# Order of ScalarE's evictions, first loads, rank-one rows, the x ring, end buffers and the gated product in an eight-core gated block with two window-attention layers

### What does this kernel compute?

```python
xn = layernorm(x)                                  # x: 8 x 2048 x 1024
# s: gated hidden layer
n  = layernorm(xn) * ln_g + ln_b
v, gate = split(silu(n @ W_hidden + b_hidden), 2)  # 2048 wide each
qk = silu(n @ W_qk + b_qk)                         # 2048 wide
q, k = qk * gamma[0] + beta[0], qk * gamma[1] + beta[1]
attn = softmax(q.T @ k / 2048, axis=-1)            # 2048 x 2048, over channels
s  = (v * sum(attn, axis=-1) * gate) @ W_out + b_out + xn
# g: two layers of window attention and a gelu-gated FFN
y = xn
for l in range(2):
    q, k, v = split(shift(y) @ wqkv[l], 3)         # 8 heads of 64
    q, k = rotary_xpos(l2norm(q) * q_scale[l], l2norm(k) * k_scale[l])
    y = y + local_attention(q, k, v, window=512) @ wo[l]
    a, b = split((layernorm(shift(y)) * lg[l] + lb[l]) @ w1[l] + b1[l], 2)
    y = y + (a * gelu(b)) @ w2[l] + b2[l]          # 2730 wide
out = x + s * silu(y)
```

### What does the change do?

ScalarE evicts HT of the next tile ahead of that tile's AT blocks. Layer 0's wqkv is loaded in its v, q and k parts, in batches of four blocks with at most two batches under way, after two x tiles; W_qk's loads come after the table product. Rows 0, 8 and 15 of the similarity get their rank-one terms on VectorE. The x tiles of the W_out stage are loaded by SyncE into a ring of three. `s` and `x` of the end have seven slots each, of which three are loaded before the last W1 unit is done, and layer 1's FFN is grouped as 7, 7 and 8 blocks. The gated product is one VectorE instruction that multiplies by RS too, and W_out is no longer scaled. The diff, cut to its core:

```diff
@@ -19,9 +19,11 @@
 WIN = 512
 HID, HIDP = 2730, 2816
 KH = HIDP // 128
-GROUPS = ((0, 8), (8, 15), (15, 22))
+GROUPS = (((0, 8), (8, 15), (15, 22)), ((0, 7), (7, 14), (14, 22)))
 EPS = 1e-5
 SUM_STEPS = (7, 8, 10, 11, 12)
+Z_DVE = (0, 8, 15)
+Z_POOL = tuple(d for d in range(16) if d not in Z_DVE)
 NEG = -1e30
 
 
...
@@ -307,11 +309,12 @@
         self.WOUT = [at("WOUTa", [128, 11, 512], BF16, 191), at("WOUTb", [128, 5, 512], BF16, 106)]
         self.VGT = at("VGT", [128, 2, 16, 128], BF16, 0)
         self.XBS = at("XBS", [128, 2, 512], F32, 184)
-        self.XR = at("XR", [128, 512], F32, 188)
+        self.XR = at("XR", [128, 3, 512], F32, 88)
         self.SO = at("SO", [128, 2, 512], F32, 180)
 
-        self.FS = at("FS", [128, 3, D], F32, 128)
-        self.FX = at("FX", [128, 3, D], F32, 140)
+        pos = (160, 168, 176, 128, 136, 144, 152)
+        self.FS = [at(f"FS{i}", [128, D], F32, p) for i, p in enumerate(pos)]
+        self.FX = [at(f"FX{i}", [128, D], F32, p + 4) for i, p in enumerate(pos)]
         self.PS = nc.alloc_psum_tensor("PS", [128, 8, 512], F32)
 
     def bank(self, b):
@@ -435,19 +438,30 @@
 
     def pool_proj(self, pool):
         h, sem = self.h, self.sem
-        for k in range(DT):
-            pool.dma_start(out=self.WQKV[0][:, k, :], in_=h["wqkv"][0][k * 128:(k + 1) * 128, :]
-                           ).then_inc(sem["wqkv_in"], 16)
+        for t in range(2):
+            pool.wait_ge(sem[f"x_in{t}"], 16)
+        for n, (p, k) in enumerate((p, k) for p in (2, 0, 1) for k in range(DT)):
+            batch = n // 4
+            part = sem["wqkv_a" if batch % 2 == 0 else "wqkv_b"]
+            if n % 4 == 0 and batch >= 2:
+                pool.wait_ge(part, 64 * (batch // 2))
+            pool.dma_start(out=self.WQKV[0][:, k, p * 512:(p + 1) * 512],
+                           in_=h["wqkv"][0][k * 128:(k + 1) * 128, p * 512:(p + 1) * 512]
+                           ).then_inc(part, 16)
         pool.dma_start(out=self.BQR[:], in_=h["bqk_row"][:]).then_inc(sem["bq_in"], 16)
-        for k in range(DT):
-            pool.dma_start(out=self.WQK[0][:, k, :],
-                           in_=h["W_qk"][k * 128:(k + 1) * 128, 0:1024]
-                           ).then_inc(sem["wqk_in"], 16)
         pool.wait_ge(sem["rot_in"], 32)
         pool.tensor_tensor(self.TAB[:].rearrange("p t f d -> p t (f d)"),
                            self.TAB[:].rearrange("p t f d -> p t (f d)"),
                            self.SQ[0][:, 0:256].unsqueeze(1).to_broadcast([128, NT, 256]),
                            op=ALU.mult).then_inc(sem["tab_done"], 1)
+        for k in range(DT):
+            if k == 0:
+                pool.wait_ge(sem["wqkv_a"], 192)
+            if k == 4:
+                pool.wait_ge(sem["wqk_in"], 64)
+            pool.dma_start(out=self.WQK[0][:, k, :],
+                           in_=h["W_qk"][k * 128:(k + 1) * 128, 0:1024]
+                           ).then_inc(sem["wqk_in"], 16)
         for t in range(NT):
             if t >= 3:
                 self.pool_qsum(pool, t - 3, 0)
@@ -505,8 +519,6 @@
             if t >= lag:
                 self.pe_qk_half(pe, 0, t - lag)
             if t < NT:
-                if t == 0:
-                    pe.wait_ge(sem["wqkv_in"], 16 * DT)
                 self.pe_qkv(pe, 0, t)
             if 1 <= t <= NT:
                 self.pe_qk_t(pe, 0, t - 1)
@@ -531,6 +543,9 @@
         for p in (2, 0, 1):
             if T >= 1 and p == 0:
                 pe.wait_ge(sem["qn_done"], T)
+            if T == 0:
+                pe.wait_ge(sem["wqkv_a"], 64 * (1 + (2, 0, 1).index(p)))
+                pe.wait_ge(sem["wqkv_b"], 64 * (1 + (2, 0, 1).index(p)))
             for k in range(DT):
                 mm = pe.matmul(self.bank(2 + p), self.HT[l][:, T % 3, k, :],
                                self.WQKV[l][:, k, p * 512:(p + 1) * 512],
@@ -594,13 +609,14 @@
                                         self.bank_bf(0)[:, k * 128:(k + 1) * 128], AF.Identity,
                                         bias=self.lnb[:, k:k + 1], scale=self.lng[:, k:k + 1])
                 ev.then_inc(sem["at_ev"], 1)
-                self.act_shift_ev(act, 0, t)
             if t >= lag:
                 self.act_silu(act, 0, t - lag)
             if 0 <= t < NT:
                 self.act_qkv_ev(act, 0, t)
             if 0 <= t + 2 < NT:
                 self.act_cast(act, 0, t + 2)
+            if 0 <= t + 1 < NT:
+                self.act_shift_ev(act, 0, t + 1)
             if t < NT:
                 self.act_window(act, t)
 
@@ -969,7 +985,7 @@
         sem = self.sem
         if k0 == 0:
             self.pe_fill_free(pe, n)
-            pe.wait_ge(sem["wout_sc"], 16 * (q // 16 + 1))
+            pe.wait_ge(sem["wout_in"], 256 * (q // 16 + 1))
             pe.wait_ge(sem[f"vgt{q % 2}"], 16 * (q // 2 + 1))
         for k in range(k0, k0 + 8):
             w = self.WOUT[0][:, k, :] if k < 11 else self.WOUT[1][:, k - 11, :]
@@ -1165,17 +1181,17 @@
         sem = self.sem
         b = d % 2
         dve.wait_ge(sem["g_ev"], 4 * (d + 1))
-        if d == 0:
-            dve.scalar_tensor_tensor(self.TR[:, 0, :], self.C[:], self.bet0[:, 0:1],
-                                     self.TR[:, 0, :], op0=ALU.mult, op1=ALU.add
+        if d in Z_DVE:
+            dve.scalar_tensor_tensor(self.TR[:, b, :], self.C[:], self.bet0[:, d:d + 1],
+                                     self.TR[:, b, :], op0=ALU.mult, op1=ALU.add
                                      ).then_inc(sem["dve_chain"], 1)
             self.dc += 1
             dve.wait_ge(sem["dve_chain"], self.dc)
-            dve.scalar_tensor_tensor(self.TR[:, 0, :], self.B1V[:], self.gs[:, 0:1],
-                                     self.TR[:, 0, :], op0=ALU.mult, op1=ALU.add
+            dve.scalar_tensor_tensor(self.TR[:, b, :], self.B1V[:], self.gs[:, d:d + 1],
+                                     self.TR[:, b, :], op0=ALU.mult, op1=ALU.add
                                      ).then_inc(sem["t_add"], 1)
         else:
-            dve.wait_ge(sem["z_done"], 4 * d)
+            dve.wait_ge(sem["z_done"], 4 * (Z_POOL.index(d) + 1))
             dve.tensor_tensor(self.TR[:, b, :], self.TR[:, b, :], self.Z[:], op=ALU.add
                               ).then_inc(sem["t_add"], 1)
         dve.wait_ge(sem["t_add"], d + 1)
@@ -1206,15 +1222,15 @@
         pool.wait_ge(sem["c_done"], 6)
         pool.wait_ge(sem["const2_in"], 16 * 10)
         pool.wait_ge(sem["qkt_tp"], 16)
-        for d in range(1, 16):
-            if d >= 2:
-                pool.wait_ge(sem["t_add"], d)
+        for n, d in enumerate(Z_POOL):
+            if n >= 1:
+                pool.wait_ge(sem["t_add"], Z_POOL[n - 1] + 1)
             for c in range(4):
                 cs = slice(c * 512, (c + 1) * 512)
                 pool.tensor_scalar(self.Z[:, cs], self.C[:, cs], self.bet0[:, d:d + 1], None,
                                    op0=ALU.mult).then_inc(ch, 1)
-                if d > 1 or c:
-                    pool.wait_ge(sem["z_done"], 4 * (d - 1) + c)
+                if n or c:
+                    pool.wait_ge(sem["z_done"], 4 * n + c)
                 pool.tensor_scalar(self.Y[:], self.B1V[:, cs], self.gs[:, d:d + 1], None,
                                    op0=ALU.mult).then_inc(ch, 1)
                 self.pc += 2
@@ -1243,7 +1259,8 @@
         sp.wait_ge(sem["o_mm"], 16)
         load_a(1)
         load_a(2)
-        sp.wait_ge(sem["z_done"], 60)
+        sp.wait_ge(sem["z_done"], 4 * len(Z_POOL))
+        sp.wait_ge(sem["t_add"], 16)
         load_a(3)
         sp.wait_ge(sem["g_mm"], 64)
         sp.wait_ge(sem["qsum"], 32)
@@ -1290,11 +1307,6 @@
         pool.wait_ge(sem["rs_done"], 16)
         load_wh(2)
         for i, (hp, c) in enumerate(self.hunits):
-            pool.wait_ge(sem["vg_silu"], 2 * i + 2)
-            if c == 0 and hp >= 2:
-                pool.wait_ge(sem[f"vgst{hp % 2}"], 16 * (hp // 2))
-            pool.tensor_tensor(self.VG[:, hp % 2, c * 512:(c + 1) * 512], self.VT[:, i % 2, :],
-                               self.GT[:, i % 2, :], op=ALU.mult).then_inc(sem["vg_mul"], 1)
             if c == 3:
                 pool.wait_ge(sem["vg_mul"], i + 1)
                 pool.dma_start(out=self.vg_scr[hp], in_=self.VG[:, hp % 2, :]
...
@@ -1452,8 +1465,16 @@
                 self.dve_res_add(dve, 0, t, (0, 1))
             if 1 <= t <= NT:
                 self.dve_rows_a(dve, t - 1)
-            if t >= 6:
+            if 6 <= t < NT + 6:
                 self.dve_rows_b(dve, t - 6)
+            dve.wait_ge(sem["vg_silu"], 2 * i + 2)
+            dve.wait_ge(sem["rs_done"], hp + 1)
+            if c == 0 and hp >= 2:
+                dve.wait_ge(sem[f"vgst{hp % 2}"], 16 * (hp // 2))
+            dve.scalar_tensor_tensor(self.VG[:, hp % 2, c * 512:(c + 1) * 512],
+                                     self.VT[:, i % 2, :], self.RS[:, hp:hp + 1],
```

(77 more changed lines are left out.)

### What does the profiler show before the change?

How to read it: one execution, slowest core, us unless ns; L and a number is a source line. 1 busy time by engine, 2 the same in 40 slices (tenths; PEclk the granted TensorE clock), 3 DMA queues, 4 the chain that set the end, 5 groups by cost and what they waited for, 6 DMA issues and landing times.

```text
span 2654.5 us, 36425 instructions; the slowest of 8 cores (2620.8 to 2654.5 us)
## 1 busy us (share of the span) xinstructions
PE 2265.4 (85%) x11832; PEld 1035.2 (39%) x11832; DVE 1204.9 (45%) x2036; ACT 985.1 (37%) x1840; POOL 803.8 (30%) x640
## 2 busy tenths in 40 slices
PE   1778788899995879999999997787998459999996
PEld 0333334344442334434444443333444224444442
DVE  3776303777763660012323235834666642323337
ACT  2555435456542574311010104434566352011122
POOL 2011231677774266411002004045632231000000
PEclk9888799899997889999999998998899579999999
DMA  7211321000014634254432202066333205132229
GB/s 152 68 48 44 66 68 33 1 1 1 1 33 99 161 79 84 56 84 57 77 40 38 32 2 59 17 161 138 96 91 86 63 2 78 17 52 32 44 73 324
DMA packets 188233, 176.54 MB, mean 67 GB/s; under 512 B 77746, under 2 KB 147730, under 8 KB 187794
## 3 DMA queue, kind: packets, MB, share of 16 engines
q0 software_dynamic: 84624, 78.79, 18.8%
q1 hardware_dynamic: 103426, 95.41, 12.1%
HBM read 193.05 MB, written 29.36 MB: 84 GB/s over the span
## 4 chain that ended last, share of the span: by engine, by line
PE 63%; DVE 10%; ACT 8%; DMA 7%; issue 6%; POOL 4%; SPq 1%; DVEq 0%; ACTq 0%; POOLq 0%
PE PS L1519 23%; PE PS L1538 10%; PE PS L1362 7%; PE PS L535 5%; PE PS L944 3%; PE PS L576 3%; DMA XR<-x 3%; PE PS L895 2%; PE PS L931 2%; PE PS L1640 2%; POOL XBS L1737 2%; ACT AT L593 2%; PE PS L976 1%; DMA FX<-x 1%; PE PS L1325 1%
## 5 line engine op out<-in xcount | busy, mean ns | idle before, releaser
L1519 PE MATMUL PS<-NTF,W1s 128*128 128x512 bf16 x2816 | 624.9, 385 | 23.5 <-ACT GE L1562 15.5
L1577 DVE SCALAR_TENSOR_TENSOR PROD<-PS,b1a,GE 128x512 bf16<-128x512 f32 x176 | 131.9, 751 | 644.9 <-PE PS L1519 473.3
L1519 PEld LDWEIGHTS PS<-NTF,W1s 128*128 128x128 bf16 x2816 | 278.6, 99 | 365.7 <-issue 44.5
L1562 ACT ACTIVATE GE<-PS,b1g 128x512 bf16<-128x512 f32 x176 | 120.9, 689 | 684.7 <-PE PS L1519 684.7
L1029 ACT ACTIVATE PTG<-PS 128x640 bf16<-128x640 bf16 (+4 forms) x256 | 164.4, 642 | 251.4 <-PE PS L931 251.3
L1362 PE MATMUL PS<-A,WH 128*128 128x512 bf16 x1024 | 232.6, 388 | 29.0 <-DMA WH<-whag 24.7
L944 PE MATMUL PS<-QK 128*128 128x512 bf16 x1024 | 244.9, 385 | 0.9 <-ACT QK L634 0.9
L1085 DVE TENSOR_REDUCE NM<-PS 128x1 f32<-128x640 f32 (+4 forms) x256 | 178.5, 734 | 136.8 <-PE PS L900 135.8
L1538 PE MATMUL PS<-W2a,PROD 128*128 128x512 bf16 x768 | 198.1, 381 | 16.4 <-DVE R L1604 16.4
L1038 ACT ACTIVATE PB<-PS,NM 128x640 bf16<-128x640 f32 (+4 forms) x256 | 184.2, 730 | 46.7 <-DVE NM L1085 46.5
L1604 DVE TENSOR_TENSOR R<-R,PS 128x512 f32<-128x512 f32 x192 | 130.8, 687 | 148.0 <-PE PS L1538 148.0
(11 more groups left out here) (164 smaller groups left out, 3088.5 us busy)
## 6 DMA issues: line engine op xcount, KB each, us to landing
W1s<-w1ag POOLq DMA_DIRECT2D x44, 512.0 KB, 5.9
VGT<-vg_scr SPq DMA_DIRECT2D x32, 512.0 KB, 5.0
XT<-x SPq DMA_DIRECT2D x16, 512.0 KB, 4.1
WH<-whag POOLq DMA_DIRECT2D x16, 512.0 KB, 7.8
R<-x SPq DMA_DIRECT2D x16, 512.0 KB, 4.3
vg_scr<-VG POOLq DMA_DIRECT2D x16, 512.0 KB, 3.2
XR<-x POOLq DMA_DIRECT2D x32, 256.0 KB, 3.4
s_scr<-SO SPq DMA_DIRECT2D x32, 256.0 KB, 2.9
```

Source lines behind the costliest of these rows:

```text
L1519: mm = pe.matmul(self.bank(b), self.W1[m % 3][:, k, side * 128:(side + 1) * 128], self.NTF[:, k, c * 512:(c + 1) * 512], start=(k == 0), s ...
L1577: dve.scalar_tensor_tensor(self.PROD[:, m - m0, c * 512:(c + 1) * 512], self.bank(2 * self.pair[l][i] + 1), self.b1a[:, KH * l + m:KH * l ...
```

### How long did it take before?

| | us |
|---|---|
| time, median of 3 runs (2648.29 to 2682.8) | 2653.27 |
| the profiled execution, its own time | 2656.05 |
| its span on the slowest core | 2654.5 |
| spans of the 8 cores | 2620.8 to 2654.5 |
| TensorE matmul busy | 2265.4 (85%) |
| VectorE busy | 1204.9 (45%) |
| ScalarE busy | 985.1 (37%) |
| GpSimd busy | 803.8 (30%) |

### What was predicted before the run?

The prediction took TensorE's work as fixed and most of the span, with gains only where TensorE waits, in four stretches: 40 + 5 + 15 - 10 + 25 + 15 = 90 us, giving 2563 us, range 2522 to 2604.

### What happened to the run time?

The kernel now needs 3.2% less time.

The changed kernel is faster: its time over that of the kernel before is 0.9676, with a 95% interval of 0.9635 to 0.9716. It took 2560.05 and 2562.34 us; the kernel before took 2639.94, 2648.29 and 2653.27 us, and 2682.8 us in a fourth execution, 1.6% above its fastest. The profiled execution took 2560.05 us, with spans of 2538.0 to 2558.5 us.

The account below looks back on a forecast made before the run.

Parts of the forecast that it names:

- ScalarE's order in the projection: Projection: with HT evicted first, TensorE's 58.4 us wait goes and the tile period falls from 17.2 to near 14.5 us; minus 40 us.
- The first loads: Start of the projection: loading V weights first, in batches, gives about 5 us.
- The weight block behind GpSimd's rank-one rows: Start of the hidden product: rows 8 and 15 on VectorE let the load TensorE awaits for 24.7 us issue earlier; minus 15 us.
- The gated product on VectorE: Hidden product: adds about 0.75 us a unit to VectorE, which sets the pace of some sixteen to twenty units; plus 10 us.
- The x ring: Attention of layer 1: the ring takes the load out of GpSimd's serial 7.0 us steps, for about 15 tiles; minus 25 us.
- the dropped scaling: Attention of layer 1: no longer scaling W_out lies off the path; no term in the sum.
- The end: After W1: seven slots, three filled early, leave 21 of 24 MB, 69 us at the same rate, from 7 us earlier; minus 15.
- The way it could have failed: Hidden stage: VectorE's in-order work stalls ScalarE and TensorE by 1.4 us in each of 64 units, giving back 90 us: 2655 us.

### Why was the prediction right in its sum, and where its terms were off?

The change made the kernel 3.2% faster, from 2647 us (the mean of three executions) to 2561 us. The forecast was 2563 us. The main causes are two. The projection is 49.7 us shorter, by ScalarE's order (30 us with that alone put back, 16 of them because TensorE's matmuls are granted more clock) and by the first loads (17 us). The attention of layer 1 is 26.4 us shorter, by the ring of x tiles (27 us with that alone put back). The end gives 13.7 us with the last W1 stage. In the hidden product a gain of 14 us and a loss of 21.6 us stand against each other.

- **ScalarE's order in the projection.** Forecast: the tile period falls from 17.2 to 14.5 us because TensorE no longer waits 58.4 us for HT, and VectorE's 12.1 us of work a tile is the next limit; 40 us. How 14.5 follows from 12.1 was not worked out. With the old order alone put back, the stage from first to last q, k, v matmul grew by 30.1 us and the kernel took 2587 to 2591 us. So the order does shorten the stage, but not by the step that the forecast named. The wait for HT went, and in the steady tiles another took its place whole: TensorE idled 3.5 us a tile before and 3.4 after. The period fell only to 15.4 us, and the fall lies in matmul time: the matmuls of a tile took 12.1 us in place of 13.6. The 24 wide ones for q, k and v ran in 5.35 us once the gap no longer stood ahead of them, and in 8.09 when it did, at a granted clock of 0.92 and 0.81. That term the forecast did not have. Nor did VectorE become the limit by its work (116.92 us busy of 153.80). ScalarE stands before the HT eviction until TensorE has transposed the tile (34.8 us in ten tiles), the norm factors for VectorE come only after it, and TensorE waits 34.0 us for VectorE's rotated q and k in the same stretch.
- **The first loads.** Forecast: 5 us. With the old loads alone put back the projection ended 16.8 us later. This term was three times too small. The forecast saw the order of the weights, but not that the weights' loads had delayed a small constant, lnb (it held ScalarE's first norm factors until 20.4 us, and until 10.6 with the new loads), and the copies of shifted rows XNH (TensorE waited 22.1 us for them, and 4.1). The two errors in the projection cancel, 45 us forecast and 49.7 measured, and that is luck.
- **The weight block behind GpSimd's rank-one rows.** Forecast: 15 us. With rows 8 and 15 back on GpSimd the hidden product took 14.1 us longer and TensorE waited 17.2 us for the block. Right in the stage; some 4 us of it are paid in the attention of layer 0, where VectorE does the rows, which the forecast left out.
- **The gated product on VectorE.** Forecast: it costs 10 us, 0.75 us in each of sixteen to twenty units, though these make 12 to 15. With the product and the scaling back on GpSimd the hidden product took 289.4 us instead of 311.0: it costs 21.6 us. The mis-sized step is the price of a unit. The instruction itself takes 0.75 us as forecast (median 751 ns), but in the first 28 units its mean is 1047 ns, and one took 9090 ns while GpSimd added a bias four times in a row. GpSimd's products had stood between those adds; without them GpSimd waits for VectorE's products (198.2 us in fourteen times) and then does its adds in a burst. The time by which VectorE's instructions exceed the shortest of their line and shape is 33 to 34 us in this stage on the eight cores, and 17 to 21 with the product back on GpSimd, nearly all of it beside GpSimd's work. That the bursts are what TensorE waits for in the missing 11 us fits these figures, but no run separates them from the product itself.
- **The x ring.** Forecast: GpSimd's 3.4 us and the 3.4 us load, in series, hold VectorE and through it TensorE; 25 us. With the single slot back, and W_out still unscaled, the stage took 310.8 us instead of 284.0, VectorE's wait for GpSimd went from 2.5 to 60.1 us, and TensorE's for VectorE from 5.9 to 31.0. Right, and that the dropped scaling brings nothing was right too.
- **The end.** Forecast: 3 MB fewer to load at the same rate, 69 us, and W1 done 7 us earlier, a figure that no row gives; 15 us, though these make 17. The end took 69.8 us, at 318 GB/s where the kernel before had 319. The figure is right and its reason is not: the loads no longer set the pace, for VectorE waited 12.5 us for them before and not at all after, and in the chain that ended last the W2 matmuls now hold 46% of this stretch and VectorE's instructions 26%. That this comes to the time of 21 MB at the old rate is a coincidence. W1's stage became 2.8 us shorter, not 7. The early loads start near 2100 us, and near 2128 us TensorE waited for a W1 block (1.3 to 6.3 us over the eight cores in this stage, and at most 1.6 us in the kernel before). With the old end put back the kernel took 2571 to 2574 us.
- **The way it could have failed.** VectorE's order was to stall the whole hidden stage by 90 us. It does stall it, but only while VectorE also has residual adds and row statistics; behind those TensorE ran 608 matmuls in a row without a wait (132.25 us). That is 21.6 us, not 90.

The six parts, put back one at a time, changed the median span by 28.0 (order), 15.5 (loads), 28.8 (ring), 9.5 (end), 11.5 (rows) and -19.7 us (product), 73.6 us together of the 85.1 us between the two kernels. The other 11.5 us were not traced to a part; 3.1 of them lie in the projection, where the order and the loads give 46.6 of its 49.7 us. So that 2563 us came within 2 us of the measured time is luck in part: the order's gain was put 10 us too high, the product's cost 12 us too low and the first loads' gain 12 us too low, and 11.5 us came from no term that a run confirms.

### What carries over to other kernels?

When one engine's order is changed so that a wait goes, ask what stood behind the moved instruction, and compare the idle time of the waiting engine, not only the wait by its name: here the wait for HT went from 58.4 to 3.2 us, and the idle time of a steady tile from 3.5 to 3.4. Then look at the busy time, for the gain lay there. Price a move of small work to an engine that sets the pace by the stage in which it does so, and add what the engine it left will do in the freed time. A load that is only moved, held back or given two more slots can be worth more than the arithmetic around it: the ring alone was 27 us, the unscaled W_out nothing. And when a part takes the forecast time, see whether what was to set its pace still does.

### What did the runs show of the hardware?

A VectorE instruction can stand still beside GpSimd's work for much longer than one instruction. From 926 to 937 us in the kernel after (core 6), by form:

```profile
L1328 POOL TENSOR_TENSOR R<-R,B 128x1024 f32<-128x1024 f32 x4 | 9.2, 2336 | 0.0
```

```profile
L1474 DVE SCALAR_TENSOR_TENSOR VG<-VT,RS,GT 128x512 bf16<-128x512 bf16 x1 | 9.1, 9090 | 2.2 <-ACT GT L1403 2.2
```

VectorE's instruction of 0.75 us took 9.09 us, the time of about four adds of GpSimd one behind the other. In the same stage one row operation of VectorE with a median of 546 ns took 8283 ns, and one on four elements per partition with a median of 170 ns took 7437 ns, both beside such adds. The adds themselves took 2.66 us at the most, with a median of 2.35. The Trainium skill, page "SBUF — State Buffer", section "Who interferes with whom", states that the two engines share one pair of ports as an exclusive lock, and that a VectorE instruction with two inputs in SBUF contends with a GpSimd instruction that reads SBUF. The trace agrees for the product, which has two such inputs; by the durations here the loser waited through several instructions and not through one.

Where a gap in TensorE's work lies can matter as much as how long it is. In the projection from 115 to 250 us (core 3) TensorE was busy for 107 us in either kernel. That held 527 matmuls at a granted clock of 0.81 (a mean of stretches at 1.2 and at 2.4 GHz) while a gap of 3.5 us stood ahead of the 24 wide matmuls of each tile, and 591 at 0.92 while gaps of 2.5 to 4.3 us stood behind them. The 24 matmuls took 7.9 to 8.1 us in the steady tiles of the first kernel and of the one with the old order put back, and 5.35 us in each steady tile of the other. What makes the clock fall after the one gap and less after the other, the runs do not show.
